# Candidate and new state through PSUM by VectorE alone, and another order of work in a recurrence step

## The edit

Tanh writes the candidate into the two PSUM banks that the transposes of the state use, instead of SBUF; VectorE multiplies it there by z in place and adds (1-z)*h from SBUF, part by part, for both halves. GpSimd no longer adds; it forms (1-z)*h of both halves and then splits both halves of the new state for the next step. ScalarE waits for the remainder of half 0's state before the tanh of half 1. On TensorE, the hT product of half 1's gates goes behind half 0's candidate; the transposes of half 0 go ahead of half 1's update gate; those of half 1 are placed between the matmuls of half 0's product, part by part. In the last step two sums take other banks.

```diff
-        r, z, cand, rest = [[spare[:, 2 * k + u, :] for u in range(2)] for k in range(4)]
+        r, z, rest = [[spare[:, 2 * k + u, :] for u in range(2)] for k in range(3)]
...
-            return (bank[6 + p] if u == 0 else bM[p])[:, at:at + D]
+            return (((bG[0], bC[0]), bM)[u][p])[:, at:at + D]
...
-                def end_of_h(n):
-
-                    pool.wait_ge(zcand_ready[0], 2 * n + 2)
-                    pool.wait_ge(rest_ready[0], n + 1)
-                    pool.tensor_tensor(hT[0][:, part(1)], cand[0][:, part(1)], rest[0][:, part(1)], ALU.add)\
-                        .then_inc(h_end_ready, 1)
-
+                for u in range(2):
+                    split_hT(u, 0)
                 for n in range(STEPS):
                     for u in range(2):
-                        split_hT(u, n)
-                    what_stays(0, n)
-                    end_of_h(n)
-                    what_stays(1, n)
+                        what_stays(u, n)
+                    if n < STEPS - 1:
+                        for u in range(2):
+                            split_hT(u, n + 1)
...
                 def candidate(u, n):
                     act.wait_ge(cand_in_psum[u], n + 1)
+                    if u == 1 and n < STEPS - 1:
+                        act.wait_ge(hN_lo_ready[0], 2 * n + 4)
                     for p in range(2):
-                        act.activation(cand[u][:, part(p)], bC[u][:, part(p)], ACT.Tanh, bias=bias[:, 2:3])\
+                        act.activation(turned(u, p), bC[u][:, part(p)], ACT.Tanh, bias=bias[:, 2:3])\
                            .then_inc(cand_ready[u], 1)
...
                 def new_h(u, n):
+
+                    dve.wait_ge(hT_lo_ready[u], n + 1)
                     for p in range(2):
                         dve.wait_ge(cand_ready[u], 2 * n + p + 1)
-                        dve.tensor_tensor(cand[u][:, part(p)], z[u][:, part(p)], cand[u][:, part(p)], ALU.mult)\
+                        dve.tensor_tensor(turned(u, p), z[u][:, part(p)], turned(u, p), ALU.mult)\
                            .then_inc(zcand_ready[u], 1)
-                    dve.wait_ge(rest_ready[u], n + 1)
-
-                    dve.wait_ge(hT_lo_ready[u], n + 1)
-
-                    for p in range(1 + u):
+                        dve.wait_ge(rest_ready[u], n + 1)
                         dve.wait_ge(zcand_ready[u], 2 * n + p + 1)
-                        dve.tensor_tensor(hT[u][:, part(p)], cand[u][:, part(p)], rest[u][:, part(p)], ALU.add)\
-                           .then_inc(h_ready[u], 2 - u)
+                        dve.tensor_tensor(hT[u][:, part(p)], rest[u][:, part(p)], turned(u, p), ALU.add)\
+                           .then_inc(h_ready[u], 1)
...
                     from_second_low(n, 1)
-                    gates_of_h(1, n)
                     update_sum(0, n)
                     candidate_of_m(0, n)
                     candidate_of_h(0, n)
                     candidate_of_h_end(0, n)
+                    gates_of_h(1, n)
                     reset_sum(1, n)
                     candidate_of_m(1, n)
-                    if n == STEPS - 1:
-                        last_sum_of_x1(0, 0)
-                    update_sum(1, n)
                     if n < STEPS - 1:
-                        turn_h(0, n)
+                        turn_h(0, n, 0)
+                        turn_h(0, n, 1)
+                        update_sum(1, n)
+                        from_first(n + 1, 0, 0)
                         candidate_of_h(1, n)
-                        from_first(n + 1, 0, 0)
                         candidate_of_h_end(1, n)
                         from_first(n + 1, 0, 1)
                         from_first(n + 1, 1, 0)
+                        from_first_low(n + 1, 0)
+                        turn_h(1, n, 0)
                         from_first(n + 1, 1, 1)
-                        from_first_low(n + 1, 0)
-                        turn_h(1, n)
+                        turn_h(1, n, 1)
                         from_first_low(n + 1, 1)
                     else:
+                        last_sum_of_x1(0, 0)
+                        update_sum(1, n)
```

More of the change, by code:

```diff
@@ L180, in build_program @@
         h_ready = halves("h_ready")
-        h_end_ready = sem("h_end_ready")
         hT_hi_ready = halves("hT_hi_ready")
@@ L373, in split_hT @@
                     pool.wait_ge(h_ready[u], 2 * n + 2)
-                    if u == 0 and n > 0:
-                        pool.wait_ge(h_end_ready, n)
                     src = before(n)[u]
@@ L960, in candidate_of_h_end, with turn_h @@
                       .then_inc(cand_in_psum[u], 1)
[L962 to L968, removed]
-                    pe.wait_ge(hN_lo_ready[1 - u], 2 * (n + u) + 2)
[L971 to L976, removed]
+                def turn_h(u, n, p):
+                    pe.wait_ge(hN_lo_ready[1 - u], 2 * (n + u) + 2)
+                    pe.wait_ge(h_ready[u], 2 * n + p + 3)
+                    for q in range(QT):
+                        i = pe.transpose(turned(u, p)[:, q * P:(q + 1) * P],
+                                         hT[u][:, (p * QT + q) * P:(p * QT + q + 1) * P], ident[:])
+                    i.then_inc(h_turned[u], 1)
                 def last_sum_of_x1(u, p):
                     if u == 0:
-                        pe.wait_ge(hN_lo_ready[1], 2 * STEPS)
+                        pe.wait_ge(*((z_ready[0], STEPS) if p == 0 else (cand_ready[0], 2 * STEPS)))
                     else:
@@ L989, in last_sum_of_h @@
                 def last_sum_of_h(u, p):
-                    wait_for_h(u, STEPS - 1, p)
+                    pe.wait_ge(h_ready[u], 2 * (STEPS - 1) + p + 3)
                     for q in range(p * QT, p * QT + QT):
```

## The program it belongs to

```python
def step(h, _):
    m_in = jnp.einsum('nm,bmd->bnd', in_matrix, h)      # both matrices are adj
    m_out = jnp.einsum('nm,bmd->bnd', out_matrix, h)
    av = jnp.concatenate([m_in, m_out], axis=-1)
    u3 = h @ u3_w.T + u3_b
    z = jax.nn.sigmoid(av @ w3_w.T + w3_b + u3)
    r = jax.nn.sigmoid(av @ w4_w.T + w4_b + u3)
    hv = jnp.tanh(av @ w5_w.T + w5_b + (r * h @ u5_w.T + u5_b))
    h = (1.0 - z) * h + z * hv
    return (h, None)
h, _ = jax.lax.scan(step, input, None, length=5)
x = _layernorm(x + h)
```

## Where the time went without the edit

| what | value |
|---|---|
| time, median of 3 runs | 135.62 us (135.62 to 136.12) |
| span of the profiled execution, slowest core | 133.5 us (cores: 132.4 to 133.5) |
| one step (75.60 to 93.20) | 17.60 us; busy: TensorE matmuls 16.05, VectorE 10.88, ScalarE 7.87, GpSimd 7.28 |
| granted TensorE clock in that step | 1.00 |
| the three longest stops of TensorE's matmuls in a step | 0.54 us before the update gate's sum of half 1 (a wait for the reset gate), 0.43 us, 1.02 us |
| z*candidate of half 0, two parts | 0.79 us at 85.58 |
| r*h of half 0, with nothing on GpSimd | 0.69 us at 82.08 |
| the second part's sum of half 0 on GpSimd | 0.85 us at 86.44 |
| tanh of half 1, two parts | 0.84 us at 89.82 |

### Its profile

One profiled execution on the slowest core, in us unless ns is written; L12 is line 12 of the kernel. 1 busy time (PEld: TensorE's weight loads), 2 busy tenths in 40 slices (PEclk: granted clock), 3 DMA queues, 4 the chain that ended last, 5 costly groups with the idle time before them and its releaser, 6 DMA issues.

```text
span 133.5 us, 1740 instructions; the slowest of 8 cores (132.4 to 133.5 us)
## 1 busy us (share of the span) xinstructions
PE 114.7 (86%) x552; PEld 90.3 (68%) x552; DVE 83.2 (62%) x228; ACT 65.9 (49%) x144; POOL 65.1 (49%) x98
## 2 busy tenths in 40 slices
PE   7589958699999998969998699986999888999730
PEld 7479636579878885758866488664887566888620
DVE  1108879977883278862667724688236984277972
ACT  3014997666966466511557113861247631266431
POOL 3022878898768623860065630446503295015570
PEclk9975799999999999999999999999999999999996
DMA  5799993000000000000000000000000000000004
GB/s 54 193 291 319 334 313 130 0 7 2 0 0 0 5 0 0 0 0 0 0 0 0 7 0 0 0 0 0 0 0 0 0 5 0 0 0 0 0 0 157
DMA packets 2312, 6.07 MB, mean 45 GB/s; under 512 B 384, under 2 KB 896, under 8 KB 2304
## 3 DMA queue, kind: packets, MB, share of 16 engines
q1 hardware_dynamic: 2160, 5.84, 14.8%
q10 hardware_dynamic: 144, 0.13, 0.3%
HBM read 5.44 MB, written 0.52 MB: 45 GB/s over the span
## 4 chain that ended last, share of the span: by engine, by line
PE 51%; DVE 14%; issue 9%; POOL 9%; DMA 8%; ACT 3%; SPq 2%; DVEq 0%; POOLq 0%
PE bank L918 21%; DMA adj_in<-adj_turned 8%; PE bank L931 5%; PE bank L928 5%; PE bank L927 5%; DVE adj_in L731 5%; DVE adj_in L719 3%; ACT adj_in L508 3%; DVE hT L739 3%; PE bank L954 3%; PE bank L871 2%; POOL hs L342 2%; PE bank L974 2%; POOL absent L290 2%; PE bank L955 2%
## 5 line engine op out<-in xcount | busy, mean ns | idle before, releaser
L384 POOL TENSOR_TENSOR adj_in<-adj_in,hT 128x512 f32<-128x512 f32 x8 | 10.9, 1360 | 33.0 <-ACT adj_in L502 33.0
L918 PE MATMUL bank<-adjT,hN_lo 128*128 128x512 f32 x80 | 22.2, 401 | 0.0
L918 PE MATMUL bank<-adjT,hN_hi 128*128 128x512 f32 x80 | 21.8, 395 | 0.0
L731 DVE TENSOR_TENSOR adj_in<-adj_in 128x256 f32<-128x256 f32 x20 | 13.9, 734 | 7.7 <-ACT adj_in L508 7.7
L918 PEld LDWEIGHTS bank<-adjT,hN_hi 128*128 128x128 f32 x80 | 14.9, 188 | 3.7 <-issue 0.2
L918 PEld LDWEIGHTS bank<-adjT,hN_lo 128*128 128x128 f32 x80 | 14.6, 188 | 3.2 <-DVE hN_lo L696 0.2
L714 DVE TENSOR_TENSOR m_lo<-bank,m_hi 128x512 fp32r<-128x512 f32 x10 | 6.9, 687 | 12.7 <-ACT m_hi L490 12.7
L514 ACT ACTIVATE hN_hi<-bank 128x256 fp32r<-128x256 f32 x16 | 5.3, 381 | 16.7 <-PE bank L974 16.7
L927 PE MATMUL bank<-m_hi,gate_hi 128*128 128x512 f32 x30 | 12.4, 412 | 0.4
L871 PEld LDWEIGHTS bank<-hs,prob 128*128 128x128 f32 x64 | 7.7, 191 | 6.4 <-POOL hs L342 6.3
L719 DVE TENSOR_TENSOR adj_in<-adj_in,hT 128x512 f32<-128x512 f32 x8 | 7.7, 959 | 6.9 <-ACT adj_in L494 6.9
(11 more groups left out here) (126 smaller groups left out, 249.8 us busy)
## 6 DMA issues: line engine op xcount, KB each, us to landing
adj_in<-adj_turned SPq DMA_DIRECT2D x8, 512.0 KB, 11.5
xT<-x_turned SPq DMA_DIRECT2D x1, 512.0 KB, 5.9
gate_in<-gate_w SPq DMA_DIRECT2D x1, 512.0 KB, 14.3
out<-adj_in SPq DMA_DIRECT2D x1, 256.0 KB, 2.5
head_in<-head SPq DMA_DIRECT2D x1, 128.0 KB, 5.8
out<-adj_in ACTq DMA_DIRECT2D x1, 128.0 KB, 1.9
out<-adj_in SPq DMA_DIRECT2D x1, 128.0 KB, 1.8
head_in<-head SPq DMA_DIRECT2D x1, 65.0 KB, 2.2
```

Of the source, the lines that this page charges most:

```text
L384: pool.tensor_tensor(rest[u], rest[u], before(n)[u][:], ALU.mult).then_inc(rest_ready[u], 1)
L731: dve.tensor_tensor(cand[u][:, part(p)], z[u][:, part(p)], cand[u][:, part(p)], ALU.mult)\
L918: i = pe.matmul(bM[o][:], part[k][:, q, :], adjT[:, k * HT + q, cols(o)], start=(first and part is parts[0] and q == 0), stop=(last and pa ...
```

## A guess before measuring

TensorE was taken as busiest, its idle time mainly waits for half 1's late state and r*h. Four times 1.85 us (7.4 us) plus some 0.5 us in the last step gave 127.7 us, range 126.3 to 130.6.

## Measured

New time over old: 0.962, so faster.

| | before | after |
|---|---|---|
| time, median of 4 runs | 135.62 us (135.19 to 136.12) | 130.47 us (130.30 to 130.51) |
| span of the profiled execution, slowest core | 133.5 us | 128.7 us (cores: 127.4 to 128.7) |
| one step, from one transposition of half 1's first part to the next | 17.63 us | 16.20 us |

The ratio is 0.962, with a 95% interval of 0.959 to 0.965: 5.15 us faster, where 7.9 us (127.7 us) were forecast. The range of 126.3 to 130.6 us holds the time, near its upper end.

The account below looks back on a forecast made before the run.

Parts of the forecast that it names:

- The main cause: Half 1's products and sums beside GpSimd's subtraction: with an operand in PSUM, about 0.4 us each; the product pair took 2.32 us.
- The second gain: VectorE's r*h of half 1, without GpSimd's sum beside it: starts as before, ends 0.55 to 0.65 us sooner.
- The step that failed: TensorE's idle time per step, 2.0 us (0.54 + 0.43 + 1.02): 1.85 us given back, four times, 7.4 us.
- Half 1's state: End of each step: tanh of half 1 at 89.15 instead of 89.82, last sum near 91.3 instead of 93.3.
- The last step: Final recurrence step, with no next product to feed: wins some 0.5 us by the shorter r*h.
- The counter-argument: PSUM operations held up by GpSimd, TensorE and ScalarE: about 0.3 us more a step, 137 us; chance of slower 0.03.

## Review

### Why the prediction was right about the cause and too large in size

**The main cause: right.** The forecast was that half 1's products and sums, held up by GpSimd's subtraction in every step, would run undisturbed with an operand in PSUM. They do: the longest of the 20 products fell from 1501 to 430 ns, and a step from 17.63 to 16.20 us. That this is the cause of the 5.15 us is shown from both sides. With the candidate put back in SBUF and the rest of the change kept, the kernel took 135.85 us, no gain at all; with nothing changed in the old kernel but one wait that lets GpSimd start its split only after half 1's sums, it took 130.28 us, against 130.47 us for the whole change. The Trainium skill has this contention in "SBUF — State Buffer", section "Who interferes with whom": two inputs in SBUF contend with a GpSimd instruction that reads SBUF, one does not; the traces agree (1.49 us for the caught product with both inputs in SBUF, 0.42 us with one).

**The new order of TensorE's work: not a cause by itself.** In the old kernel it brought nothing (135.81 against 135.55 us). Within the change it is needed: without it the kernel took 133.20 us. VectorE now makes four operations for half 0 where it made three and GpSimd one, and only the sooner candidate of half 0 pays for that: with the old order r*h of half 1 starts 0.74 us later in the step than in the old kernel. The remainder of r*h also ran into GpSimd's (1-z)*h in the last step and took 1.67 instead of 0.69 us.

**The second gain, a shorter r*h of half 1: right in kind, off in size.** It was forecast to end 0.55 to 0.65 us sooner, because GpSimd's half of the sum no longer runs beside it. It does take 0.69 instead of 1.23 us, but it starts later: counted from the step's first matmul on half 1's rounded state (76.96 before, 74.75 after), it started at 9.66 and now at 9.85 us, and ended at 10.89 and now 10.54 us, 0.35 us sooner. The forecast let VectorE begin half 0's work about 0.7 us sooner and need about 0.8 us more for it. It began 0.51 us sooner (first product at 8.62 and 8.11 us) and needed 0.70 us more before r*h (1.04 and 1.74 us). TensorE reached half 0's last candidate product 0.62 us sooner (7.68 and 7.06 us), and tanh and first product each follow at a slightly longer distance than before (0.50 for 0.43 us, 0.55 for 0.51 us). The size of this gain decided little: with the one wait alone in the old kernel, r*h kept its 1.23 us and the time was 130.28 us.

**The step that failed: 1.85 us a step out of 2.0 us of idle time.** The forecast counted 0.54 + 0.43 + 1.02 = 2.0 us in which TensorE stood idle in each step, and gave nearly all of it back. The 0.54 us, called a stop of the matmuls in the table of the profile before too, is the idle time of the weight loads (PEld). The matmul ahead of that sum ends at 86.44, and the sum begins at 86.54:

```profile
86.04 0.40 PE L931 MATMUL bank<-m_lo,gate_hi 128*128 128x512 f32 x1
...
86.54 0.19 PEld L927 LDWEIGHTS bank<-m_hi,gate_hi 128*128 128x128 f32 x1 [0.54 <-ACT adj_in L494]
86.54 0.50 PE L927 MATMUL bank<-m_hi,gate_hi 128*128 128x512 f32 x1
```

One step of the kernel before and one of the kernel after (stretch, its length, busy time of the matmuls, the weight loads, VectorE, ScalarE, GpSimd, granted clock, DMA):

```profile
75.50:93.13 17.63, 16.08 (x71) 12.28 (x71) 10.91 (x20) 7.87 (x16) 7.28 (x7) 1.00 0.00 1
...
72.69:88.89 16.20, 15.95 (x71) 12.05 (x71) 9.57 (x21) 8.27 (x16) 5.99 (x7) 1.00 0.01 1
```

The matmuls were busy for 16.08 of 17.63 us, so the idle time was 1.55 us (by the profile, which models the ends of matmuls). A step shorter by 1.85 us would have taken 15.78 us, less than the time for which the matmuls are busy in it. Between the starts of the steps' first matmuls on half 1's state lie 17.63 us before; after, they are 16.58 us once (58.17 to 74.75; that step is told of below) and 16.19 and 16.20 us in the next two. So the gain is 1.43 us: 1.30 us of idle time and 0.13 us of busy time. Of the 0.25 us still idle, 0.24 us is the wait for half 0's second sum.

**Half 1's state: sooner by 1.5 us, forecast 2.0.** Counted from the same matmul, the tanh of half 1 was forecast at 12.19 us and came at 12.49 us (before: 12.86). The forecast had it 0.67 us sooner, more than the 0.55 to 0.65 us of r*h from which that was to follow, and r*h itself brought 0.35 us. The tanh begins with the end of the second of two sigmoids (12.49 us); the last candidate product is done at 12.35 and the remainder of half 0's state, on which the new wait is, at 12.39 us. The sums for the sigmoids and the candidate's products all stand in TensorE's list behind the transposes of half 0's second part, which wait for VectorE's fourth operation on half 0 (82.86 to 84.68: 1.82 us, where 0.4 us each make 1.6). From the tanh to the last sum 2.15 us were forecast and 2.37 us measured: each operation takes 0.42 us, but a sum that reads the product just made starts 0.53 us after it, an independent product only 0.34 us after the sum ahead. How much a still sooner state would bring is not shown. The profile puts down no idle time of TensorE to half 1's state any more; its transposes start 0.33 and 0.39 us behind the matmul ahead (88.56 to 88.89, 89.37 to 89.76), where matmuls in a row start 0.23 us apart, so about 0.26 us a step may still hang on it, an estimate from these starts.

**The last step: wrong.** It was forecast to win 0.5 us and lost 0.28 us. From its first matmul on half 1's state to the tanh of half 1 it takes 12.84 and 12.85 us (112.22 to 125.06 before, 107.14 to 119.99 after): r*h ended 0.31 us sooner, but TensorE, which has the final sums to do there, was not waiting for it and got to its last candidate product no sooner. Then product, sum, product, sum end 2.39 us after the tanh started (119.99 to 122.38), where two products and two sums ended after 1.99 us (125.06 to 127.05). GpSimd has nothing to split in that step, so there was no collision to win back; only the longer chain was left.

**The counter-argument** that operations on PSUM might be held up after all, or be slower, did not come true: 0.42 us, as in SBUF when nothing is beside them.

The sum, from the profiled executions: up to the last step's first matmul on half 1's state the recurrence wins 5.33 us (36.82 to 112.22 before, 37.07 to 107.14 after), where four times 1.85 us, 7.4 us, were forecast. From there to the end 0.28 us are lost, and the executions differ by 0.25 us ahead of the recurrence; that leaves 4.8 us, the difference of the spans (133.5 and 128.7 us).

### What to carry to other kernels

When one instruction of VectorE takes a multiple of its usual time, look at what GpSimd ran at that moment before reordering anything else: the shortest, median and longest time of the line (390, 440, 1501 ns) show it at a glance, and the chain of waits hides it as "issue". Two cures were worth the same here: an operand in PSUM (together with VectorE making all sums and a new order on TensorE), or one wait that moves GpSimd's instruction to a time when VectorE has nothing urgent. The wait is the far smaller edit, and it cost nothing because GpSimd's result was not needed until later. The collision in front of a step's end also swallowed the 0.59 us that the new order alone had won ahead of it, so it had to go first; and since each reordering decides anew which pairs meet, all lines with two inputs in SBUF are to be looked at again after it. And before idle times are added up to a gain, they are to be held against the length of the step less the busy time: here 2.0 us were counted where 1.55 us were idle.

### What was not expected

The collision doesn't care which instruction it catches: with the same GpSimd subtraction it was the second product, or (with TensorE's order alone changed) the first sum, 1.8 us for two sums instead of 0.75 us, and the step's length stayed the same within 0.02 us.

In the changed kernel the first product of half 1 starts 0.55 us after its tanh starts in three steps (0.59 us in the last), but 0.92 us in the second step of the five, and that step is 0.38 us longer, 16.58 us for 16.20. It is so on all eight cores, and in three other kernels of this study that have VectorE make all sums. No wait in the profile accounts for it. On every core of the changed kernel a transfer of instructions starts 0.64 to 0.83 us after this product does; whether the two are linked is not shown, and the cause stays open.
